# Group-normalised attention on one core: v's parts between tiles of maxima, projection's weights and next x's work moved

### Which function is being tuned?

```python
# x: (16, 512, 32, 32) f32; 32 norm groups, 8 heads of 64, n = 1024 positions
x_norm = group_norm32(x, gamma, beta)
qkv = einsum('oc,bchw->bohw', w_qkv, x_norm) + b_qkv
q, k, v = split(qkv, 3, axis=1)              # each (b, H, d, n)
attn = softmax(einsum('bhdn,bhdm->bhnm', q, k) * d ** -0.5, axis=-1)
out = einsum('bhnm,bhdm->bhdn', attn, v)
return x + einsum('oc,bchw->bohw', w_proj, out) + b_proj
```

### Which lines change?

In TensorE's front, v's eight parts and the first eight tiles of maxima alternate; the matmuls that spread v's norms and biases write to `O` instead of `G`, right behind them; the transposes of the last group of q, k, v weights stand behind tile 9; the wait for all copies of weights stands at the first use of `O` in the loop. ScalarE squares the last group earlier, reads the rows from `O` ahead of v's second half. VectorE splits v later, reduces 13 tiles (12 before) ahead of projection's beta products, and casts and copies the maxima sooner. In the loop VectorE does the second tile's reduction and the cast ahead of next x's work of that step, and three of next x's places move.

```diff
--- before.py
+++ after.py
@@ -263,9 +263,9 @@
 
 
 
-        XS_AT = (((0, 5), (0, 5)), ((1, 5), (1, 5)), ((1, 12), (1, 13)), ((2, 5), (2, 5)))
-        X_HI_AT = ((0, 7), (1, 7), (1, 15), (2, 7))
-        X_LO_AT = (((1, 0), (1, 1)), ((1, 8), (1, 10)), ((2, 0), (2, 1)), ((2, 8), (2, 10)))
+        XS_AT = (((0, 5), (0, 5)), ((1, 5), (1, 5)), ((1, 10), (1, 12)), ((2, 5), (2, 5)))
+        X_HI_AT = ((0, 7), (1, 7), (1, 13), (2, 7))
+        X_LO_AT = (((0, 8), (0, 10)), ((1, 8), (1, 9)), ((1, 15), (1, 15)), ((2, 8), (2, 10)))
         STATS_AT = ((1, 3), (2, 3), (2, 6), (3, 1))
         CHANNEL_AT, MEAN_AT = (3, 1), (3, 2)
         RSTD_AT = ((3, 7), (3, 7), (3, 8), (3, 10), (3, 10))
@@ -613,6 +613,9 @@
 
                 g, u = s // STEPS, s % STEPS
                 half, mt = u // NT, u % NT
+                if s == 0:
+
+                    pe.wait_ge(s_wtev, WT)
                 if mt == 0:
 
                     wait(pe, o_evac[KH], 2 * g + half)
@@ -630,6 +633,9 @@
 
                 g, m = n // UNITS, n % UNITS
                 j = m % 4
+                if n == 0:
+
+                    pe.wait_ge(s_wtev, WT)
                 if j == 0:
 
                     wait(pe, o_evac[QH], 2 * g + m // 4)
@@ -729,30 +735,28 @@
                 project_qk(0, group, 0, parts=1, first=(group == 0))
                 if group >= 2:
                     transpose_weights(GROUPS_OF_TILES[1][3 * group - 6:3 * group - 3])
+            pe.wait_ge(k_hi, HI_PLACED)
+            pe.wait_ge(k_lo, LO_PLACED)
+            pe.wait_ge(var_read, 1)
             for mt in range(NT):
                 if mt % 4 == 0:
                     pe.wait_ge(qk_lo, 3 + mt // 4)
                 project_v(0, mt, G[mt // 4], parts=1)
-
-            pe.wait_ge(k_hi, HI_PLACED)
-            pe.wait_ge(k_lo, LO_PLACED)
-            pe.wait_ge(var_read, 1)
-            first_maxima(range(0, 4))
-            transpose_weights(GROUPS_OF_TILES[2])
-            first_maxima(range(4, 8))
+                first_maxima([mt])
             pe.wait_ge(s_diag, 1)
-            pe.wait_ge(v_ready, 2)
             for j in range(2 * CT):
-                mm = nc.tensor.matmul(G[j // CT][:, (j % CT) * P:(j % CT + 1) * P], ones32,
+                mm = nc.tensor.matmul(O[j // CT][:, (j % CT) * P:(j % CT + 1) * P], ones32,
                                       diag[:, j, :], start=True, stop=True)
             mm.then_inc(s_rows, 1)
-            first_maxima(range(8, STEPS))
+            first_maxima((8, 9))
+            transpose_weights(GROUPS_OF_TILES[2])
+            first_maxima(range(10, STEPS))
             max_transpose(0)
-            pe.wait_ge(s_rowcp, 1)
+            pe.wait_ge(v_ready, 1)
             for part in range(3):
                 queries_keys(1, 0, part)
+            pe.wait_ge(s_rowcp, 1)
             transpose_weights(GROUPS_OF_TILES[PROJ])
-            pe.wait_ge(s_wtev, WT)
 
             def next_values(g, t, parts):
                 for part in parts:
@@ -940,14 +944,12 @@
             weights_hi(1, then[0:4])
             evac_qk(0, 1)
             evac_qk(0, 2)
+            squares(last)
             evac_weights(then[0:2])
             weights_hi(1, then[4:6])
             evac_weights(then[2:3])
             evac_qk(0, 3)
             evac_weights(then[3:6])
-            squares(last)
-            evac_v(0, 0, G[0])
-            evac_v(0, 1, G[1])
             weights_hi(2, last)
             act.wait_ge(s_vsc, 1)
             act.wait_ge(s_const, 1)
@@ -955,10 +957,12 @@
                 col = vsc[:, j:j + 1] if j < CT else by_pair(bias)[:, j - CT, 2:3]
                 made = nc.scalar.activation(diag[:, j, :], ident32[:, :], ACT.Copy, scale=col)
             made.then_inc(s_diag, 1)
+            evac_v(0, 0, G[0])
+            act.wait_ge(s_rows, 1)
+            nc.scalar.copy(vnorm_r, O[0][:, :])
+            nc.scalar.copy(vbias_r, O[1][:, :]).then_inc(s_rowcp, 1)
+            evac_v(0, 1, G[1])
             evac_weights(last)
-            act.wait_ge(s_rows, 1)
-            nc.scalar.copy(vnorm_r, G[0][:, :])
-            nc.scalar.copy(vbias_r, G[1][:, :]).then_inc(s_rowcp, 1)
             squares(proj)
             weights_hi(PROJ, proj)
             evac_weights(proj)
@@ -1279,26 +1283,27 @@
             weights_lo(then[3:4])
             split_qk_lo(0, 2)
             balance_scales(1)
+            beta_products(last[0:2])
             weights_lo(then[4:6])
             split_qk_lo(0, 3)
-            beta_products(last)
-            split_v(0, 0, G[0])
-            split_v(0, 1, G[1])
+            beta_products(last[2:3])
             factors(2)
             value_norms()
             first_reductions(range(0, 4))
             balance_ratio(2)
             weights_lo(last)
             first_reductions(range(4, 8))
+            split_v(0, 0, G[0])
+            split_v(0, 1, G[1])
             balance_scales(2)
-            first_reductions(range(8, 12))
+            first_reductions(range(8, 13))
             dve.wait_ge(s_rowcp, 1)
             beta_products(proj)
-            first_reductions(range(12, STEPS))
+            first_reductions(range(13, STEPS))
+            cast_maxima(0)
             factors(PROJ)
-            cast_maxima(0)
+            copy_maxima(0)
             weights_lo(proj)
-            copy_maxima(0)
 
             for g, b, p, t, s, n in steps():
                 has_next = g + 1 < ALL_PAIRS
@@ -1330,6 +1335,10 @@
                     for op in range(5):
                         if (p, t) == rstd_at[op]:
                             group_rstd(nb, op)
+                for i in tiles[1:]:
+                    reduce_tile(g + 1, i, M)
+                if t == MX_CAST_AT and has_next:
+                    cast_maxima(g + 1)
                 if b + 1 < BATCH:
                     for i in range(CT):
                         for half in range(HALVES):
@@ -1337,10 +1346,6 @@
                                 x_lo(b + 1, i, half)
                             if (p, t) == xs_at(b)[i][half]:
                                 normalise(b + 1, i, half)
-                for i in tiles[1:]:
-                    reduce_tile(g + 1, i, M)
-                if t == MX_CAST_AT and has_next:
-                    cast_maxima(g + 1)
                 if (g, t) in BIAS_AT:
                     add_bias(BIAS_AT[g, t])
                 if (g, t - 1) in MOST_AT:
@@ -1424,12 +1429,12 @@
             balance(1)
             gamma_rows(last)
             weight_norms(2)
-            balance(2)
             for par in range(2):
                 for hd in range(2):
                     constant(qk[0:D, par, hd, K2, :], MX_UNIT)
                     constant(qk[0:D, par, hd, Q2, :], 0.0)
             nc.gpsimd.memset(vb[:, :, :, :, D:D + 1], 1.0).then_inc(s_filled, 1)
+            balance(2)
             pool.wait_ge(s_rowcp, 1)
             gamma_rows(proj)
             weight_norms(PROJ)
```

### What does the profiler show before the change?

One profiled execution on the slowest core, in us unless ns is written; L12 is line 12 of the kernel. 1 busy time (PEld: TensorE's weight loads), 2 busy tenths in 40 slices (PEclk: granted clock), 3 DMA queues, 4 the chain that ended last, 5 costly groups with the idle time before them and its releaser, 6 DMA issues.

```text
span 3354.4 us, 101099 instructions
## 1 busy us (share of the span) xinstructions
PE 3257.4 (97%) x40728; PEld 2047.7 (61%) x40728; DVE 2301.5 (69%) x4055; ACT 2765.9 (82%) x4100; POOL 2547.6 (76%) x2239
## 2 busy tenths in 40 slices
PE   4899999999999999999999999999999999999998
PEld 2456666666666666666666666666666666666665
DVE  7676776767676676776767767676776767766664
ACT  5788888888888888888888888888888888888886
POOL 5577777778777777777777777777777777777776
PEclk9999999999999999999999999999999999999999
DMA  4587878878898787887888798798887887887886
GB/s 126 95 149 140 163 149 164 162 144 168 152 156 163 149 166 149 163 155 155 164 155 160 147 167 159 147 170 149 163 157 154 161 155 162 149 154 145 142 154 131
DMA packets 1343538, 512.66 MB, mean 153 GB/s; under 512 B 1242464, under 2 KB 1291616, under 8 KB 1343072
## 3 DMA queue, kind: packets, MB, share of 16 engines
q1 hardware_dynamic: 1343072, 506.19, 79.7%
HBM read 69.74 MB, written 33.55 MB: 31 GB/s over the span
## 4 chain that ended last, share of the span: by engine, by line
PE 78%; DVE 6%; POOL 6%; ACT 5%; issue 2%; SPq 1%; DMA 1%; DVEq 0%; ACTq 0%
PE G L523 15%; PE F L602 11%; PE G L553 10%; PE G L651 8%; PE M L565 6%; PE O L608 6%; PE O L610 6%; PE O L609 6%; PE S L582 5%; PE S L583 5%; POOL flo L1457 3%; POOL plo L1450 2%; DVE mx L1102 2%; DVE fmx L1092 1%; ACT f L904 1%
## 5 line engine op out<-in xcount | busy, mean ns | idle before, releaser
L1457 POOL TENSOR_TENSOR flo<-f,fhi 128x512 f16<-128x512 f32 x1024 | 1172.8, 1167 | 420.2 <-ACT f L904 374.7
L1450 POOL TENSOR_TENSOR plo<-p,phi 128x512 f16<-128x512 f32 x1024 | 1201.2, 1175 | 331.3 <-ACT p L893 331.2
L1092 DVE TENSOR_REDUCE fmx<-F 128x1 f32<-128x1024 f32 x512 | 626.5, 1224 | 558.7 <-PE F L602 558.7
L1102 DVE TENSOR_REDUCE mx<-M 128x1 f32<-128x512 f32 x1016 | 698.3, 687 | 368.8 <-PE M L565 367.4
L893 ACT ACTIVATE phi<-S 128x512 f16<-128x512 f32 x1024 | 624.9, 610 | 351.3 <-PE S L583 351.1
L523 PE MATMUL G<-xh,wT 128*128 128x512 f16 x3072 | 761.4, 381 | 11.3 <-DVE xh L1066 11.3
L893 ACT ACTIVATE p<-S 128x512 f32<-128x512 f32 x1024 | 626.5, 612 | 0.0
L902 ACT ACTIVATE fhi<-F,fbias 128x1024 f16<-128x1024 f32 x512 | 573.7, 1120 | 16.7 <-DMA fhiT<-fhi 11.3
L904 ACT ACTIVATE f<-F,fbias 128x1024 f32<-128x1024 f32 x512 | 578.0, 1129 | 0.0
L602 PE MATMUL F<-qk 128*128 128x512 f16 x2048 | 526.2, 379 | 3.2 <-ACT f L904 2.1
L608 PE MATMUL O<-vb,phi 128*128 128x65 f16 x4096 | 477.3, 194 | 7.3 <-POOL plo L1450 6.5
(11 more groups left out here) (132 smaller groups left out, 5456.0 us busy)
## 6 DMA issues: line engine op xcount, KB each, us to landing
xin<-in_x_dram SPq DMA_DIRECT2D x64, 512.0 KB, 4.1
qk<-qkhi SPq DMA_DIRECT2D x256, 128.0 KB, 3.2
qk<-qkhi SPq DMA_DIRECT2D x512, 64.0 KB, 2.1
yb<-in_x_dram SPq DMA_DIRECT2D x60, 512.0 KB, 3.9
out_dram<-yb SPq DMA_DIRECT2D x60, 512.0 KB, 3.0
qk<-qklo SPq DMA_DIRECT2D x128, 128.0 KB, 3.0
qk<-qklo SPq DMA_DIRECT2D x256, 64.0 KB, 2.5
fhiT<-fhi SPq DMA_TRANSPOSE x512, 3.2
```

What stands on the lines that cost most here:

```text
L1092: nc.vector.tensor_reduce(fmx[:, n % 2:n % 2 + 1], F[:, :], AX.X, ALU.max, negate=True).then_inc(f_max, 1)
L1102: nc.vector.reduce_max(mx2[:, t, half:half + 1], bank[:, :], AX.X).then_inc(reduced, 1)
L1450: nc.gpsimd.tensor_tensor(plo[:, s % 2, :], p32[:, s % 2, :], phi[:, s % 2, :], ALU.subtract).then_inc(plo_done, 1)
L1457: lo = nc.gpsimd.tensor_tensor(flo[:, n % 2, cols], f32[:, cols], fhi[:, n % 2, cols], ALU.subtract)
```

### What were the times without the change?

| | before |
|---|---|
| median of runs | 3356.31 us |
| profiled execution, its own time | 3356.1 us |
| its span | 3354.4 us |
| TensorE matmul busy | 3257.4 us (97%) |
| ScalarE busy | 2765.9 us (82%) |
| GpSimd busy | 2547.6 us (76%) |
| VectorE busy | 2301.5 us (69%) |

### What happened to the run time?

New time over old: 0.9926, so faster.

The changed kernel takes 3332.86 us (median of four runs, 3332.15 to 3333.52), the kernel before, run beside it, 3357.09 us (3354.09 to 3361.91). The ratio is 0.9926, with a 95% interval of 0.9909 to 0.9944: 24 us less, about three times what was forecast.

A forecast was written before the change was run, and what follows sets the result against it. The prediction took TensorE to bound the loop, and a chain of small works between VectorE, ScalarE and TensorE the stage before it. 3356.3 less 4.5 (front) and 3 (loop) gave 3349 us, range 3340 to 3359.

The forecast's parts named there:

- the loop's term: Loop: second reduction ahead of next x's work removes a quarter to a third of TensorE's reduction waits, 3 us.
- The front: Stage before the loop's first matmul at 99.02 us: shorter waits of TensorE, less some time back, sum to 4.5 us less.
- The squares placed ahead of copies of weights: Front: last group's squares delay weight copies TensorE waits for; with a later copy of v, about 1.5 us back.
- the base: Loop, 230 to 3200 us: TensorE's waits for a reduction, summing to 12.6 us, of which a share was to go.
- The way to end slower: Loop: next x's two subtractions ahead of next pair's first maxima delay ScalarE's exponentials up to 1 us per batch; 3364 us.

### Why was the prediction wrong?

The forecast was 3349 us (3340 to 3359); 3332.86 us came, outside the range. The direction was right; the loop's term was too small by a factor of nearly six, and the mechanism behind it was not seen.

- **The front, forecast at 4.5 us, was right in its sum.** The loop's first scores start 5.9 us sooner in the trace, and the kernel with the changed front alone measured 0.9986 (0.9976 to 0.9995) of the kernel before, 4.7 us. That the sum came out is in part luck, as its parts were off. The squares placed ahead of copies of weights cost 3.4 us (v's first matmul at 61.66 for 58.27 us), where 1.5 us were set for them and a later copy of v: 1.7 us from TensorE's longer wait, and 1.7 us since the twelve matmuls behind the wait took 4.44 us for 2.75 at a granted clock of 0.61 in the mean for 1.00. More came back than forecast behind v, in part from something not foreseen: projection's beta products on VectorE took 5.8 us in all before (80.50 to 86.31) and 3.3 us after (79.33 to 82.64), since GpSimd's products of the same weights no longer run beside them. With GpSimd's fills put back in front of its products these ran beside again, and three of VectorE's four took 1.47 to 1.58 us instead of 0.7.
- **The step that failed is the loop's term**: with the second reduction ahead of next x's work, "a quarter to a third" of 12.6 us of TensorE's waits for reductions was to go, 3 us (a quarter to a third is 3.2 to 4.2), and the rest to move to the next step's reduction. No row was given for this share. The waits did not move: of the 12.6 us 10.0 went, in 29 of 35 places. The loop gave 17.0 us in the traces, a median of 1.18 us in each of batches 1 to 14 and the rest in batch 0 and in single steps; by the medians of the runs it gave 20.7 us over the kernel with the changed front alone. The share was too small, the base was too small, and the mechanism was missed.
- **The base.** 12.6 us is the time for which no matmul was running. A matmul's row is 0.38 us long while the next can start 0.22 us behind it, so a wait of 0.48 us (a tile of maxima started at 379.89 instead of 379.41 us) shows as 0.32, and one of 0.16 or less as nothing. The weight loads of the same line had waited for the same reductions 68.3 us in 222 places; after the change it is 34.2 us in 166. That view, which the forecast did not read, would have warned that more could come than 12.6 us, but as an upper bound only: in a kernel as fast as the changed one, with a maximum in place of next x's subtraction, the loads still waited 53.5 us in 222 places.
- **The mechanism, and the main cause of the result.** The forecast took next x's subtraction as work that only changes its place in VectorE's queue, of one length everywhere. Its own row of two of them, 2.77 us, was the sign that this is not so, as one alone takes 0.68 us. In the place that a subtraction had ahead of a reduction in pair 1, it took 1.14 us: it reads two operands from SBUF and was held until GpSimd's running subtraction ended (at 378.68 us; it ended 0.55 us later). The same holds for all 117 of 124 such subtractions that started beside GpSimd: each ended 0.54 to 0.55 us after GpSimd's instruction. The second reduction behind it, and TensorE behind that, waited with it. With the reduction first, the subtraction starts in GpSimd's gap (370.96 to 371.81 us) and takes 0.68 us. With the second reduction alone put back behind next x's work, the kernel took 3357.46 us, 0.9998 (0.9988 to 1.0007) of before: as much as the whole gain, the front's included. With the new front, the order and places of before, and a maximum over the same block (one SBUF operand, 0.67 us beside GpSimd) in place of the subtraction, it measured 3332.06 us, against 3353.51 us with the subtraction. So it was the hold and not the place in the queue: the order of the queue pays since it takes the hold out of TensorE's way.
- **The places** of next x's work had no term of their own. With them put back alone the kernel took 3341.27 us, so under the new order they bring about 8 of the 24 us; with the new places but the old order of the reduction a batch is 0.48 us longer than before's. They pay (0.6 us per batch) only with the new order, and the order brings 12 us without them and 24 us with them.
- **The way to end slower**, next x's two subtractions ahead of the next pair's first maxima, up to 1 us in each of 15 batches, is there, at 0.53 us per batch, about 8 us in all. They take 3.20 us there for 2.77 and hold GpSimd, whose low part then holds TensorE (0.36 us of idle time): the delay came by GpSimd, where the forecast had it come by ScalarE's exponentials. It was outweighed.

The Trainium skill states this hold on its page "SBUF — State Buffer", section "SBUF: two separate sides": VectorE and GpSimd share one pair of SBUF ports as an exclusive lock, taken for a whole instruction by GpSimd or by a VectorE operation in a 2-port mode or with two SBUF inputs (the latter only against a GpSimd operation that reads SBUF), and whichever comes second blocks. The traces agree: the subtraction ended 0.55 us after GpSimd's instruction did. The same page's section "Who interferes with whom" says that VectorE's plain reductions do not take part in it on this chip; with 0.67 us beside GpSimd the trace agrees here too.

### What carries over to other kernels?

A VectorE operation that lasts longer in one place than in another, with the same shape, may be held by GpSimd: compare the durations of one line by place, and what GpSimd runs beside them, before moving anything, and put work with two SBUF operands where GpSimd is idle and behind what TensorE waits for. To size what TensorE may gain, read the distances between starts of the same matmul step by step, since idle time behind matmuls of 512 columns left out the first 0.16 us of a wait here. A loss of half a microsecond in a step of a batch is 7 to 8 us of this kernel, so multiply before calling a stall small.

### What did the runs show of the hardware?

- The same subtraction of 128x512 on VectorE (f32 and f16 in SBUF, f16 out) took 0.68 us alone and up to 1.64 us (1.14 in the median of all 124 in the kernel before) when it met a running GpSimd operation; projection's product with a sum 0.70 and 1.47 us. Normalising (one SBUF input, f32) took 0.53 to 0.55 us in 84 of its 128 places of the changed kernel and 0.87 to 0.88 us in the other 44, all of them beside GpSimd, so one SBUF input does not make an operation free of it. Subtractions with one input in PSUM and one in SBUF took at most 0.69 us beside GpSimd, and a reduction to a maximum, over PSUM or SBUF, 0.67 to 0.69 us.
- It goes both ways: projection's four products on GpSimd took 4.93 us ahead of VectorE's and 5.82 us beside them; its low part, 1.16 us as a rule, took 1.60 us beside two subtractions of VectorE in a row.
- No wait is recorded for any of it. The held instruction only looks longer, and its engine looks busy: VectorE's busy time fell by 46 us with the same instructions.
